# Attention scores two heads at a time, with the rotary swap done by DMA

**Profiler page.** How to read it: one execution, slowest core, us unless ns; L and a number is a source line. 1 busy time by engine, 2 the same in 40 slices (tenths; PEclk the granted TensorE clock), 3 DMA queues, 4 the chain that set the end, 5 groups by cost and what they waited for, 6 DMA issues and landing times.

```text
span 387.4 us, 18843 instructions
## 1 busy us (share of the span) xinstructions
PE 366.0 (94%) x8005; PEld 266.4 (69%) x8005; DVE 311.8 (80%) x749; ACT 247.8 (64%) x513; POOL 230.4 (59%) x179
## 2 busy tenths in 40 slices
PE   7899998999999999999999999999999899999995
PEld 3788888864765655665665665665666589888884
DVE  2677777778989969878788698698678997988886
ACT  4468888766796586586585684783877554433442
POOL 9245777757967369769769679589999500000000
PEclk9999999999999999999999999999999999999999
DMA  7491000030011101201102102001100000000000
GB/s 270 177 394 67 0 0 0 0 108 2 3 56 30 29 0 45 63 0 54 54 0 63 45 0 81 27 0 27 27 4 2 3 3 2 2 28 27 0 27 27
DMA packets 6133, 16.91 MB, mean 44 GB/s; under 512 B 992, under 2 KB 2528, under 8 KB 5728
## 3 DMA queue, kind: packets, MB, share of 16 engines
q1 hardware_dynamic: 5696, 16.45, 12.3%
q10 hardware_dynamic: 416, 0.16, 0.2%
HBM read 15.57 MB, written 1.05 MB: 43 GB/s over the span
## 4 chain that ended last, share of the span: by engine, by line
PE 36%; POOL 26%; issue 18%; DVE 14%; ACT 4%; POOLq 0%; DVEq 0%; ACTq 0%
POOL arena L1356 11%; POOL w_hi L1363 5%; PE ps_s L437 5%; PE ps_o L437 4%; PE ps_s L419 3%; PE ps_s L421 3%; PE ps_qk L419 3%; PE ps_s L420 3%; PE ps_qk L421 3%; PE ps_qk L420 3%; POOL raw_qk L1365 2%; POOL w_lo L1367 2%; PE ps_s L430 2%; PE ps_o L430 2%; POOL raw_o L1365 2%
## 5 line engine op out<-in xcount | busy, mean ns | idle before, releaser
L1356 POOL TENSOR_TENSOR arena<-arena 128x1024 f32<-128x1024 f32 x32 | 75.6, 2366 | 42.4 <-DVE arena L1039 42.3
L826 ACT COPY k_bd<-arena 32x1024 f32<-32x1024 f32 x64 | 66.8, 1044 | 5.9 <-POOL arena L1356 4.9
L1035 DVE TENSOR_TENSOR arena<-ps_qk,tab 128x1024 f32<-128x1024 f32 x32 | 38.9, 1216 | 26.1 <-PE ps_qk L421 26.0
L850 ACT COPY p_bd<-turned 32x512 f32<-32x512 f32 x64 | 39.4, 616 | 22.8 <-DVE turned L1068 21.7
L419 PE MATMUL ps_qk<-hs_hi,w_lo 128*128 128x512 f16 (+2 forms) x132 | 48.9, 374 | 0.4 <-DVE hs_lo L1126 0.3
L421 PE MATMUL ps_qk<-hs_hi,w_hi 128*128 128x512 f16 (+2 forms) x132 | 48.9, 373 | 0.0
L420 PE MATMUL ps_qk<-hs_lo,w_hi 128*128 128x512 f16 (+2 forms) x132 | 48.9, 373 | 0.0
L419 PE MATMUL ps_o<-w_hi,hs_lo 128*128 128x256 f16 x128 | 34.9, 273 | 0.7 <-ACT v_s L843 0.7
L419 PE MATMUL ps_s<-o_hi,w_lo 128*128 (+1 forms) x128 | 34.9, 273 | 0.3 <-DVE arena L1249 0.3
L420 PE MATMUL ps_s<-o_lo,w_hi 128*128 (+1 forms) x128 | 34.9, 273 | 0.0
L421 PE MATMUL ps_s<-o_hi,w_hi 128*128 (+1 forms) x128 | 34.9, 273 | 0.0
(11 more groups left out here) (179 smaller groups left out, 1028.6 us busy)
## 6 DMA issues: line engine op xcount, KB each, us to landing
raw_qk<-w_qk_dram SPq DMA_DIRECT2D x6, 512.0 KB, 3.4
arena<-w_first_dram SPq DMA_DIRECT2D x1, 2520.0 KB, 9.3
arena<-w_first_dram SPq DMA_DIRECT2D x1, 2100.0 KB, 13.9
raw_v<-w_v_dram SPq DMA_DIRECT2D x7, 256.0 KB, 2.6
raw_o<-w_o_dram SPq DMA_DIRECT2D x7, 256.0 KB, 2.6
w_gru<-w_conv_dram SPq DMA_DIRECT2D x1, 1024.0 KB, 4.7
xT<-x_t_dram SPq DMA_DIRECT2D x1, 896.0 KB, 8.7
w_gru<-w_ih_dram SPq DMA_DIRECT2D x1, 768.0 KB, 4.5
```

The source lines that it names most:

```text
L826: last = nc.scalar.copy(k_bd[rows, :, half * BH:(half + 1) * BH, h, :], k_s[rows, :, half * BH:(half + 1) * BH, :])
L850: last = nc.scalar.copy(p_bd[part, half, :, STEPS * (b % 2):STEPS * (b % 2 + 1)], turned[part, half, :, :])
L1035: nc.vector.tensor_tensor(into[:, 0].rearrange("p a b t -> p (a b) t"), src.rearrange("p a b t -> p (a b) t"), over(cos, 2 * BH), ALU.mult)
L1356: nc.gpsimd.tensor_tensor(into, both[:, 0], both[:, 1], ALU.add).then_inc(qk_rotated, 1)
```

**Starting point.**

- time, median of three runs: 389.77 us (389.55 to 390.05)
- profiled execution: 389.5 us, span 387.4 us
- TensorE busy: 366.0 us, 94%
- VectorE busy: 311.8 us, 80%
- ScalarE busy: 247.8 us, 64%
- GpSimd busy: 230.4 us, 59%
- chain that ended last: TensorE 36%, GpSimd 26%, issue 18%, VectorE 14%, ScalarE 4%

**Computes.**

```python
hs = gru(cond_2048, x)                       # 32 sequences x 32 steps x 256
q, k, v = (hs @ W.T for W in (Wq, Wk, Wv))   # 32 heads of 64
q, k = (a * cos + rotate_half(a) * sin for a in (q, k))
    # rotate_half: concatenate([-a[32:], a[:32]]) within each head
a = softmax(causal(q @ k.T / 8)) @ v         # sequences of 32: every head sees all of it
x = x + a @ Wo.T + bo
y = depthwise_causal_conv(x, w=cond_2048) + b
x = x + top2_of_8_experts(y)
```

**Patch.** Rows of queries and keys keep their natural order, two heads of 64 in 128 rows, and the scores of two heads are one product. The rotary sines are multiplied before the halves of each head are swapped, and four DMAs per rotation swap them. ScalarE makes the high parts of the next weights. The second query projection of a group lies between the halves of the attention. The convolution's weights are spread by DMA into a tile of their own.

```diff
-        k_bd = sb("k_bd", [P, 2, BATCH, PER_GROUP, STEPS])
+        k_bd = sb("k_bd", [P, HP, BATCH, 2, STEPS])
+        conv_bd = sb("conv_bd", [P, CH_GROUPS, CB, STEPS, 2], F16)
...
+            # sync engine
+            def swap(j, half, pair):
+                sp.wait_ge(qk_sines, j * 4 + (2 * half + pair + 1))
+                for head in range(2):
+                    for a in range(2):
+                        into, of = (HEAD_DIM * head + HALF * h for h in (a, 1 - a))
+                        sp.dma_start(swapped[into:into + HALF, pair, :], prods[of:of + HALF, pair, 1, :])\
+                            .then_inc(qk_swapped[pair], 16)
+
+            def spread_conv(m):
+                for c in range(CB):
+                    rows, groups = slice(STEPS * c, STEPS * (c + 1)), slice(m * STEPS, (m + 1) * STEPS)
+                    sp.dma_start(conv_bd[rows, groups, c], conv_w[rows, groups]).then_inc(conv_spread[m], 16)
+
+            def group(g, more):
+                swap(g + 1, 1, 0)
+                swap(g + 1, 1, 1)
+                if more:
+                    sp.wait_ge(qk_w_ready, 2 * g + 2)
+                    load(raw_qk, w_qk, g + 1, qk_loaded)
+                sp.wait_ge(v_w_ready, g + 1)
+                load(raw_v, w_v, g + 1, v_loaded)
+                sp.wait_ge(o_w_ready, g + 2)
+                load(raw_o, w_o, g + 1, o_loaded)
+                swap(g + 2, 0, 0)
+                swap(g + 2, 0, 1)
...
             # TensorE: score
-                    for part in range(2):
+                    for hp in range(HP):
                         for b in range(TILE_B):
                             seq = half * BH + tile * TILE_B + b
-                            mm = pe.matmul(ps_s[STEPS * b:STEPS * (b + 1), half, tile * P:(tile + 1) * P],
-                                           q_s[:, part, seq, :], k_bd[:, part, seq, :, :],
-                                           start=(part == 0), stop=(part == 1), skip_group_check=True)
+                            at = tile * P + hp * PAIR
+                            mm = pe.matmul(ps_s[STEPS * b:STEPS * (b + 1), half, at:at + PAIR],
+                                           q_s[:, hp, seq, :], k_bd[:, hp, seq, :, :], start=True, stop=True,
+                                           skip_group_check=True)
...
             # TensorE: group
-                attend(g, 0)
-                score(g + 1, 0)
                 attend(g, 1)
-                pe.wait_ge(qk_products, g * 4 + 8)
+                score(g + 1, 0)
                 project_o(g, HALF_FIRST)
                 score(g + 1, 1)
-                pe.wait_ge(qk_w_ready, g + 1)
-                pe.wait_ge(x2_updated, g * 4 + 8)
                 project_qk(g + 2, 0)
                 pe.wait_ge(v_w_ready, g + 1)
                 project_v(g + 1)
-                project_qk(g + 2, 1)
+                project_qk(g + 2, 1, range(1))
+                attend(g + 1, 0)
+                project_qk(g + 2, 1, range(1, 2))
...
             # ScalarE: spread_k, the high parts of weights (head_v and head_w_o alike), group
-                for h in heads:
-                    rows = slice(HALF * h, HALF * (h + 1))
-                    last = nc.scalar.copy(k_bd[rows, :, half * BH:(half + 1) * BH, h, :],
+                for e in range(2):
+                    rows = slice(HEAD_DIM * e, HEAD_DIM * (e + 1))
+                    last = nc.scalar.copy(k_bd[rows, :, half * BH:(half + 1) * BH, e, :],
                                           k_s[rows, :, half * BH:(half + 1) * BH, :])
+            def head_qk(j, pair):
+                act.wait_ge(qk_loaded, (j - 1) * 16)
+                act.wait_ge(qk_projected, j * 4 + (pair - 1))
+                nc.scalar.activation(qk_half(w_hi, QK_AT, pair), qk_half(raw_qk, 0, pair), ACT.Copy, scale=SPLIT).then_inc(w_headed, 1)
...
             def group(g):
-                spread_k(g + 1, 1, early)
+                head_o(g, 0)
+                head_o(g, 1)
+                head_qk(g + 2, 0)
+                spread_k(g + 1, 0)
                 head_o(g, 2)
                 head_o(g, 3)
+                spread_k(g + 1, 1)
                 exponent(g + 1, 0)
-                spread_k(g + 1, 1, late)
+                head_qk(g + 2, 1)
+                head_v(g)
+                head_w_o(g, WO_AT)
                 spread_p(g + 1, 0)
                 exponent(g + 1, 1)
-                for n in range(TILES // 2):
-                    take_v(g + 1, range(n, n + 1))
-                    spread_p(g + 1, 1, range(n, n + 1))
-                spread_k(g + 2, 0, range(PER_GROUP))
-                head_o(g + 1, 0)
-                head_o(g + 1, 1)
+                take_v(g + 1)
+                spread_p(g + 1, 1)
...
             # VectorE: rotate (three products before, two now), group
+                nc.vector.tensor_tensor(into[:, 1], src, over(sin, 2 * BH), ALU.mult).then_inc(qk_sines, 1)
+                nc.vector.tensor_tensor(into[:, 0], src, over(cos, 2 * BH), ALU.mult).then_inc(qk_products, 1)
...
             def group(g):
-                softmax_front(g + 1, 0)
+                tail_o(g, 0)
+                tail_o(g, 1)
+                rotate(g + 1, 1, 1)
                 tail_o(g, 2)
                 tail_o(g, 3)
-                normalize(g + 1, 0)
+                softmax_front(g + 1, 0)
                 dve.wait_ge(x2_updated, g * 4 + 4)
                 for n in range(4):
                     add_o(g, n, HALF_FIRST)
-                turn_probs(g + 1, 0)
+                softmax_back(g + 1, 0)
                 softmax_front(g + 1, 1)
                 rotate(g + 2, 0, 0)
                 softmax_back(g + 1, 1)
                 rotate(g + 2, 0, 1)
                 rotate(g + 2, 1, 0)
-                rotate(g + 2, 1, 1)
-                tail_o(g + 1, 0)
-                tail_o(g + 1, 1)
...
             # GpSimd: add_products, group
                 pool.wait_ge(qk_products, j * 4 + (n + 1))
+                pool.wait_ge(qk_swapped[pair], (j * 2 + (half + 1)) * 64)
...
+            def group(g, order, last=False):
+                add_products(g + 1, 0, 1)
+                split_qk(0, order + 1)
+                add_products(g + 1, 1, 0)
+                add_products(g + 1, 1, 1)
+                split_qk(1, order + 2)
+                split_all(raw_v, V_AT, order + 3, v_w_ready)
+                split_all(raw_o, WO_AT, order + 4, o_w_ready)
+                if last:
+                    split_conv(0)
+                add_products(g + 2, 0, 0)
```

More of the change, by code:

```diff
@@ L100 @@
 KEEP_C = 4
-ROT = 6
+ROT = 4
 TAB_MASK = ROT * STEPS
@@ L197, in block_kernel @@
         y_hi, y_lo = o_hi, o_lo
-        hid_hi = sb("hid_hi", [P, 2, QT], F16)
-        hid_lo = sb("hid_lo", [P, 2, QT], F16)
+        hid_hi, hid_lo = (k_bd[:, n, :, :, :].rearrange("p b e t -> p (b e t)").bitcast(F16)[:, 0:2 * QT]
+                          .rearrange("p (u c) -> p u c", u=2) for n in range(2))
         logits = sb("logits", [P, TILES, EXPERTS])
@@ L215, in qk_w, with qk_half @@
             return w[:, a:a + DIM]
+        def qk_half(w, at, pair):
+            return w[:, at:at + QK_COLS].rearrange("p (k n c) -> p k n c", k=KC, n=2)[:, :, pair, :]
         def v_w(w, k):
@@ L307, in block_kernel @@
         qk_projected = sem("qk_projected")
+        qk_sines = sem("qk_sines")
         qk_products = sem("qk_products")
+        qk_swapped = [sem(f"qk_swapped{pair}") for pair in range(2)]
         qk_rotated = sem("qk_rotated")
@@ L332, in block_kernel @@
         conv_w_split = sem("conv_w_split")
-        conv_bd_dve = sem("conv_bd_dve")
-        conv_bd_pool = sem("conv_bd_pool")
+        conv_zeroed = sem("conv_zeroed")
+        conv_spread = [sem(f"conv_spread{m}") for m in range(KC)]
         x_turned = sem("x_turned")
@@ L388, in _ @@
             load(raw_o, w_o, 0, o_loaded)
-            sp.wait_ge(update_gates, STEPS)
[L391 to L399, removed]
@@ new lines, in _ @@
+            sp.wait_ge(update_gates, STEPS)
+            sp.dma_start(conv_raw, w_conv[:, 0:STEPS]).then_inc(conv_loaded, 16)
+            for half in range(2):
+                for pair in range(2):
+                    swap(0, half, pair)
+            swap(1, 0, 0)
+            swap(1, 0, 1)
+            with sp.Fori(0, GROUPS - 3) as g:
+                group(g, True)
+            group(GROUPS - 3, False)
+            swap(GROUPS - 1, 1, 0)
+            swap(GROUPS - 1, 1, 1)
+            sp.wait_ge(conv_zeroed, 1)
@@ L403, in _ @@
+            sp.wait_ge(conv_w_split, 1)
+            sp.dma_start(conv_raw, w_conv[:, STEPS:2 * STEPS]).then_inc(conv_loaded, 16)
+            spread_conv(0)
+            sp.wait_ge(conv_w_split, 2)
+            spread_conv(1)
             with sp.Fori(0, QUARTERS - 1) as n:
@@ L511, in project_qk @@
                 for pair in pairs:
+                    if half == 0 and not isinstance(j, int):
+                        pe.wait_ge(qk_w_ready, j * 2 + (pair - 3))
```

(179 more changed lines are left out.)

27 lines of the change are left out of this document (5 added, 22 removed).

**Effect.** About level: a run takes 0.4% more time than it did.

With the change the kernel takes 391.55 us (391.23 to 392.32, six runs), against 390.1 us before in the same comparison: a ratio of 1.004, with a 95% interval of 1.0028 to 1.0053. It is slower by 1.5 us where 10 us less were forecast. The profiled execution spans 389.8 us, against 387.4 us.

What follows compares the result with a forecast made beforehand. TensorE was taken to set the pace of the head-group loop. 11 us from scores plus 3 us from waits, minus 4 us of new waits, gave about 10 us less: 379.5 us, range 372 to 388.5.

Steps and rivals of the forecast that it cites:

- What bounds the middle: Head-group loop: TensorE sets the pace, busy 26.3 of about 27 us; the other engines have about 5 us or more spare.
- The score products: TensorE's 16 score halves: 64 instructions with 64 columns instead of 128, 0.7 to 0.8 us less each, together 10.5 to 12 us.
- The gain as a whole: TensorE in the head groups: 11 us from shorter scores plus 3 us from shorter waits, before 4 us of costs.
- 3 us of waits: TensorE's wait for o_lo before the second attention half, 3.7 us over six groups, should shrink by about 3 us.
- The copies in the steady groups: Before the second score half: the swap's copies add 0.5 us of new wait per group, 3 us.
- The length of a swap: Each rotation, before GpSimd may add: four copies of 128 KB behind one another take about 3.5 us by estimate.
- 1 us in the prologue: Prologue: 1 us of new wait allowed for the swap's copies.
- The way to the other side: Each group: swap takes 6 us or more, TensorE waits about 3 us before its scores, about 392 us; slower 0.15.

**Why the prediction was wrong.**

The main cause: the four copies that swap the sine products of a rotation take 4.2 to 5.8 us, and where no other work covers them that time is paid: 7.9 us at the start of the head groups (from the first rotation to the second score half of the second group) and 5.1 us at their end (from the second score half of the last group but one to the last attention). The five groups between are the middle; each group's scores are made in two halves. With all copies left out the kernel took 377.3 us against 391.55 us with them, so they cost 14.3 us; the change's gain, 13.1 us against the kernel before, is eaten by them.

**What bounds the middle: right.** The forecast was that TensorE sets the pace of a head group and the other engines have time to spare. From one group's attention to the next the time fell from 27.88 to 26.25 us, 1.6 us per group, while the forecast's terms (two score halves shorter by 0.7 to 0.8 us each, 0.5 us of TensorE's wait for the low part of the attention's output gone, 0.5 us of new wait) give about 1.5 us. The stretch of 26.86 us that was read as one group before the change ends 1.0 us short of the next attention; over a whole group TensorE was busy for 27.3 of 27.88 us, which leaves the reading as it was.

**The score products: right.** The new length was taken from attention products of the same 64 columns, 1.16 us, against 1.95 us; it came out at 1.10 us, and the sixteen halves together fell from 31.3 to 18.6 us of products.

**The gain as a whole: right, in part by luck.** The forecast was 14 us before costs, 11 us of scores and 3 us of waits. Without the copies 13.1 us were measured. But the stages show it spread otherwise: 11.0 us in the middle, where the terms give about 10 us, 2.7 us at the end, and nothing at the start, where four of the sixteen halves should have given about 3 us. Without the copies TensorE stands still there for 3.3 us, before the change for 0.7 us.

**The copies in the steady groups: right, at 0.5 us.** The new wait before the second score half was forecast at 0.5 us per group; the trace shows 0.48 to 0.54 us in groups 1 to 6. Leaving out all copies shortens the five middle groups by 2.9 us.

**The length of a swap: too short.** About 3.5 us was estimated for four copies behind one another, from transfers that land after 1.8 and 2.6 us. That left out that each issue occupies the issuing engine for about 0.6 us. The first swap took 4.3 us and the first of the second halves 5.8 us. With one copy of all 128 rows in place of four, which leaves the halves unswapped, the kernel took 384.3 us, 7.2 us less. The Trainium skill, "DMA: Bandwidth & Descriptors", section "Rules for kernel authors", advises one transfer of 128 partitions over two to disjoint halves of them, since they serialize. The 7.2 us agree with the advice. What this case's trace shows in line is the issues; most of the transfers land about 2.4 us after their own issue.

**"1 us in the prologue": the step that failed.** The start was taken as a place where the swap adds little, against keys that are spread in 2.1 us instead of 4.2 us. But there the swap lies on the path twice: the second half's rotation must wait until the first half's copies have landed and been summed, and TensorE runs out of other work meanwhile (its two longest waits there are 2.7 us and 2.4 us). The start grew by 8.0 us, and without copies it is as long as before (37.96 against 37.83 us). Without copies in the first group alone the kernel took 386.4 us, 5.1 us less; with buffers that spare its second half that wait, 389.2 us, 2.35 us less.

**The end: not in the sum at all.** Behind the last rotation TensorE has nothing left to project, so the last score half waits 3.9 us for its queries. Leaving out the last two swaps gave 387.7 us, 3.9 us less. The forecast's 3 us are six groups at 0.5 us; no term stands for the last group.

**The way to the other side: named wrongly in place.** It was described as a swap of 6 us that makes TensorE wait 3 us in every group, about 392 us. That this is near the measured 391.55 us is chance. Two swaps at the start took 5.7 and 5.8 us, but those of the steady groups took 4.2 to 4.7 us and cost TensorE 0.5 us per group; the time was lost in the two stages with no other work.

**The clock: not foreseen.** The gaps drew TensorE's granted clock down, to 0.50 (1.2 GHz) behind the last one; it had been at 1.00 throughout before the change. Filling the three long gaps with idle products gave 388.8 us, 2.8 us less, with the copies as they are. This is inside the 14.3 us, since without copies the clock stayed at 1.00. The Trainium skill, "TensorE: Matmul & The Clock Gate", section "HAM oscillation — how this bites in real kernels", describes products that begin at half clock after TensorE has waited for a DMA. This case's trace agrees: 0.50 in the 4 us from 292 us, after the 3.9 us wait for queries whose copies were under way.

Not settled: why one copy of the second half's first swap landed after 3.9 us rather than 2.4 us (the queries' four copies were issued behind it, but no run here took them away alone); why four of the 128 issues took 1.1 to 2.1 us, one of them in the last swap; and 1.6 us between the copies' cost by the medians (14.3 us) and by the three stages of the two profiled executions (15.9 us). The length of the end also varied by 1.5 us between runs whose code is the same there (38.7 to 40.2 us); that is why removing 6.3 us from the start gave only 5.1 us in all. The granted clock averaged 0.91 to 0.92 in the end of these runs, but its low spell fell differently: in the kernel with the change the last score half itself ran at it (1.94 us), before a wait for weights that was then short (0.2 us); in the others the half took 1.10 us, the wait 1.0 us, and the low spell lay on the products behind it.

**What to carry to other kernels.**

A latency that a steady loop hides is paid in full in the stages before and after it: sum the first and the last pass by themselves, step by step, and ask which buffers make their steps serial. Count a DMA from the issuing engine's queue and not from the landing time alone; several small copies cost their issues one after another. A wait on TensorE may cost more than its length, since the products behind it can run at half clock.

**What the runs showed of the hardware.**

One DMA of 32 rows between places in SBUF (128 KB) kept its issuing engine for 0.53 to 0.63 us in 124 of 128 cases, and for 1.1 to 2.1 us in the other four; one of 128 rows (512 KB) kept it for 0.49 to 0.56 us. In the median the landing came 2.4 us after the issue for 128 KB and 2.9 us for 512 KB. So four times the bytes cost 0.5 us more, while four issues in line put the last landing 4.2 us or more behind the first issue.

In the kernel with the change, TensorE's gaps of 2.7 and 2.4 us and of 3.9 us were followed by stretches in which its granted clock was at the half level (0.76, 0.82 and 0.50 on average in the windows of 4 us shown); with idle products in the three gaps the same windows had 1.00. Another wait of 2.4 us, with one copy per swap, was not followed by a lower clock: it stayed at 1.00 from 108 to 124 us.
